# Seven normalisation phases that begin with one quad, late weight loads on GpSimd's queue, and every third low part from batch 40 on made by GpSimd

### What is the reference?

```python
def _ada_gcn(xn, weight, bias):              # xn: (N=512, B=64, L=128)
    x_norm = xn / jnp.maximum(jnp.linalg.norm(xn, axis=-1, keepdims=True), 1e-12)
    mean_sim = jnp.einsum('nbl,mbl->nm', x_norm, x_norm) / B       # 512 x 512
    k = max(int(N * 0.3), 1)
    _, idx = jax.lax.top_k(mean_sim, k + 1)
    ...                                       # mask of the k nearest, without self
    A = jnp.where(mask, mean_sim, 0)
    deg = A.sum(axis=0)
    dinv = jnp.where(deg > 0, jax.lax.rsqrt(deg), 0)
    An = dinv[:, None] * A * dinv[None, :]
    return jnp.einsum('sd,sbl->dbl', An, jnp.einsum('nbl,lo->nbo', xn, weight)) + bias

x = _layernorm(x + _L0_gnn_ref(x, adj, L0_gnn_bias), axis=-1)      # the change is here
x = _layernorm(x + _L1_gnn_ref(x, adj, adj, L1_gnn_bias), axis=-1)
x = _layernorm(x + _L2_gnn_ref(x, adj, W_lang, W_grav, W_V, W_O, gate_logit, log_sigma), axis=-1)
x = _layernorm(x + _L3_gnn_ref(x, adj, L3_gnn_bias), axis=-1)
```

### What does the change do?

- The phases are of 1, 2, 2, 3, 3, 2 and 3 quads instead of 2, 2, 2, 3, 3 and 4. The square inside the chain of the norms goes from VectorE to ScalarE. The squares shared with VectorE are those of quads 0 and 2, and row sums, squares, clamps, refinements and stores stand at other batches.
- The products for `mix.lang` are made one before and three after the row sums of quads 1 and 2, and their high and low parts are made in three portions, with the first two units between them on VectorE.
- The rows of batches 30 to 35 are spread by GpSimd's queue too (`BY_POOL` 36 instead of 30). The loads of `wo`, `wg` and `wv` go from SyncE's queue, where they stood among the rows of batches 36 to 47, to GpSimd's, beside its batches 40, 44 and 52.
- From batch 40 on GpSimd makes the low part of every third batch (eight of them: 40, 43, ... 61), and then the `partition_all_reduce` of the greatest norm.
- GpSimd's preparation of the second layer's bias (`tokens.on_pool`) goes from this block to the end of GpSimd's part of `neighbours`.

```diff
@@ -250,11 +250,11 @@
         self.k.nc.scalar.activation(self.root, self.d, ACT.Ln).then_inc(self.root_r, 1)
         act.wait_ge(self.root_r, 1)
         self.k.nc.scalar.activation(self.rn, self.root, ACT.Exp, scale=-0.5).then_inc(self.chain, 1)
+        act.wait_ge(self.chain, 1)
+        self.k.nc.scalar.activation(self.root, self.rn, ACT.Square).then_inc(self.chain, 1)
 
     def refine(self, dve):
         nc, d, root, rn = self.k.nc, self.d, self.root, self.rn
-        dve.wait_ge(self.chain, 1)
-        nc.vector.tensor_tensor(root, rn, rn, ALU.mult).then_inc(self.chain, 1)
         dve.wait_ge(self.chain, 2)
         nc.vector.scalar_tensor_tensor(root, d, -0.5 * S_RN, root, ALU.mult, ALU.mult).then_inc(self.chain, 1)
         dve.wait_ge(self.chain, 3)
@@ -343,6 +343,21 @@
             pieces.append((slice((d + 1) * P, N), self.regions[d][:, P:], scale))
         return pieces
 
+    def hi_of(self, act, ds, done):
+        act.wait_ge(self.scale_r, 1)
+        act.wait_ge(self.prod, done)
+        for d in ds:
+            for cs, src, scale in self.scaled_pieces(d):
+                last = self.k.nc.scalar.activation(self.at(self.hi, d, cs), src, ACT.Copy, scale=scale)
+            last.then_inc(self.hi_r, 1)
+
+    def lo_of(self, dve, ds, done):
+        dve.wait_ge(self.hi_r, done)
+        for d in ds:
+            for cs, src, scale in self.scaled_pieces(d):
+                self.k.nc.vector.scalar_tensor_tensor(self.at(self.lo, d, cs), src, scale, self.at(self.hi, d, cs), ALU.mult,
+                                                      ALU.subtract).then_inc(self.lo_r, 1)
+
     def hi_direct(self, act):
         act.wait_ge(self.scale_r, 1)
         for d in range(C):
@@ -458,6 +473,7 @@
         self.rn_in = [k.sem(f"rn_in{r}") for r in range(ring)]
         self.unit_ready, self.hi_ready, self.lo_ready, self.gram_done = (k.sem(n) for n in (
             "unit_ready", "hi_ready", "lo_ready", "gram_done"))
+        self.lo_by_pool = k.sem("lo_by_pool")
         self.gmax_all, self.top_r, self.top_root, self.weights_r = (k.sem(n) for n in (
             "gmax_all", "top_ready", "top_root", "weights_chain"))
 
@@ -473,11 +489,30 @@
         need(queue, self.unit_ready, b - self.ring + 1)
         queue.dma_start(self.rnb[b % self.ring], self.k.rn_rows[b].partition_broadcast(P)).then_inc(landed[b % self.ring], 16)
 
+    def on_pool(self, b):
+
+        return self.layer == 0 and b >= 40 and b % 3 == 1
+
+    def lows_done(self, eng, b):
+        if self.layer != 0:
+            return need(eng, self.lo_ready, b + 1)
+        pool = sum(self.on_pool(i) for i in range(b + 1))
+        need(eng, self.lo_ready, b + 1 - pool)
+        need(eng, self.lo_by_pool, pool)
+
+    def lo_on_pool(self, pool, b):
+        r = b % self.R
+        pool.wait_ge(self.hi_ready, b + 1)
+        pool.wait_ge(self.gram_done, b - self.R + 1)
+        self.k.nc.gpsimd.tensor_tensor(self.lo[:, r, :], self.unit[:, r, :], self.hi[:, r, :],
+                                       ALU.subtract).then_inc(self.lo_by_pool, 1)
+
     def unit_of(self, dve, b, landed, nth):
         r = b % self.R
         dve.wait_ge(landed[b % self.ring], nth * 16)
         need(dve, self.hi_ready, b - self.R + 1)
-        need(dve, self.lo_ready, b - self.R + 1)
+        if b >= self.R:
+            self.lows_done(dve, b - self.R)
         self.k.nc.vector.tensor_tensor(self.unit[:, r, :], self.k.X[:, b, :], self.rnb[b % self.ring],
                                        ALU.mult).then_inc(self.unit_ready, 1)
 
@@ -513,7 +548,7 @@
 
     def gram(self, pe, base, r, first=False, final=False):
         nc, hi, lo, pair, diag = self.k.nc, self.hi, self.lo, self.pair, self.diag
-        pe.wait_ge(self.lo_ready, base + r + 1)
+        self.lows_done(pe, base + r)
         pe.wait_ge(self.hi_ready, base + r + 1)
         for i in range(C):
             stat = hi[:, r, i * P:(i + 1) * P]
@@ -551,7 +586,7 @@
         self.k.nc.scalar.activation(self.k.s(TMP_B), self.k.s(TMP_A), ACT.Sqrt).then_inc(self.top_root, 1)
 
 
-PHASES = (2, 2, 2, 3, 3, 4)
+PHASES = (1, 2, 2, 3, 3, 2, 3)
 CHUNKS = B // 4
 
 
@@ -568,14 +603,14 @@
     mx, mxall, chain, tops = k.sem("adj_max"), k.sem("adj_max_all"), k.sem("dve_chain"), k.sem("greatest_lengths")
     tokens.ident_r = consts
     sq_act, sq_dve, sums, b1_in, w2_r = (k.sem(n) for n in ("sq_on_act", "sq_on_dve", "sums", "b1_in", "w2_ready"))
-    SHARED = 2
-    ROW_SUMS_BEFORE = {0: 4, 1: 5, 5: 6, 7: 7, 10: 8, 15: 9, 17: 10, 20: 11, 25: 12, 28: 13, 29: 14, 32: 15}
-    SQUARES_BEFORE = {1: (5,), 2: (5,), 3: (6,), 5: (6,), 6: (7,), 7: (7,), 9: (8,), 10: (8,), 13: (9,), 15: (9,), 16: (10,),
-                      17: (10,), 20: (11, 11), 23: (12,), 25: (12,), 26: (13,), 28: (13, 14), 29: (14,), 31: (15,), 32: (15,)}
-    CLAMP_BEFORE = {5: 2, 13: 3, 23: 4, 36: 5}
-    REFINE_BEFORE = {1: 1, 7: 2, 16: 3, 25: 4, 38: 5}
-    STORE_BEFORE = {7: 1, 12: 2, 20: 3}
-    BY_POOL = 30
+    SHARED = (0, 2)
+    ROW_SUMS_BEFORE = {2: 4, 5: 5, 7: 6, 11: 7, 14: 8, 18: 9, 22: 10, 25: 11, 29: 12, 33: 13, 36: 14, 39: 15}
+    SQUARES_BEFORE = {1: 4, 2: 4, 3: 5, 4: 5, 5: 6, 6: 6, 9: 7, 10: 7, 12: 8, 13: 8, 16: 9, 17: 9, 20: 10, 21: 10, 23: 11, 24: 11,
+                      27: 12, 28: 12, 31: 13, 32: 13, 34: 14, 35: 14, 37: 15, 38: 15}
+    CLAMP_BEFORE = {5: 2, 15: 3, 26: 4, 33: 5, 43: 6}
+    REFINE_BEFORE = {7: 2, 17: 3, 28: 4, 35: 5, 45: 6}
+    STORE_BEFORE = {4: 1, 9: 2, 18: 3, 30: 4}
+    BY_POOL = 36
     LAG = 2
     with ExitStack() as ctx:
         late_rows = k.sb(ctx, "late_rows", [P, 2, N])
@@ -607,15 +642,17 @@
 
         def squares_on_vector(dve, q, js):
             dve.wait_ge(x_in[q], 16)
+            need(dve, sums, 4 * (q - 1))
             for j in js:
                 nc.vector.tensor_tensor(squares[q % 2][j], k.X[:, 4 * q + j, :], k.X[:, 4 * q + j, :],
                                         ALU.mult).then_inc(sq_dve, 1)
 
         def row_sums(pe, q):
             phase, i = phase_of[q], row_of[q]
-            pe.wait_ge(sq_act, 2 * min(q + 1, SHARED) + 4 * max(q + 1 - SHARED, 0))
-            if q < SHARED:
-                pe.wait_ge(sq_dve, 2 * (q + 1))
+            by_dve = 2 * sum(shared <= q for shared in SHARED)
+            pe.wait_ge(sq_act, 4 * (q + 1) - by_dve)
+            if q in SHARED:
+                pe.wait_ge(sq_dve, by_dve)
             if q == phase.quads[0] and i > 0:
                 pe.wait_ge(phases[phases.index(phase) - 2].clamped, 1)
             for j in range(4):
@@ -642,17 +679,6 @@
                         sp.dma_start(tokens.b1b[:], tokens.b1.partition_broadcast(P)).then_inc(b1_in, 16)
                 for b in range(BY_POOL, B):
                     sim.spread_row(sp, b, phase_of[b // 4].stored[b // 4], by_sync)
-                    if 36 <= b < 40:
-                        sp.wait_ge(mix.lang.prod, C)
-                        mix.load_rows(sp, "wo", mix.a, b - 36)
-                    if b == 47:
-                        for phase in phases[-2:]:
-                            for q in phase.quads:
-                                sp.wait_ge(phase.stored[q], 16)
-                        sp.wait_ge(tops, 2)
-                        mix.load_value_weights(sp, ops)
-                        sp.wait_ge(sums, B)
-                        mix.load(sp, "wg", mix.b)
 
             @block.gpsimd
             def _(pool):
@@ -673,28 +699,43 @@
                     if b in STORE_BEFORE:
                         phases[STORE_BEFORE[b]].store(pool)
                     sim.spread_row(pool, b, phase_of[b // 4].stored[b // 4], sim.rn_in)
-                for phase in phases[-2:]:
-                    phase.store(pool)
-                tokens.on_pool(k, pool, w2_r, b1_in)
-                pool.wait_ge(tops, 3)
+                phases[-2].store(pool)
+                pool.wait_ge(mix.lang.prod, C)
+                for c in range(C):
+                    mix.load_rows(pool, "wo", mix.a, c)
+                for b in range(B):
+                    if sim.on_pool(b):
+                        sim.lo_on_pool(pool, b)
+                    if b == 44:
+                        phases[-1].store(pool)
+                        pool.wait_ge(sums, B)
+                        mix.load(pool, "wg", mix.b)
+                    if b == 52:
+                        for phase in phases:
+                            for q in phase.quads:
+                                pool.wait_ge(phase.stored[q], 16)
+                        pool.wait_ge(tops, 3)
+                        mix.load_value_weights(pool, ops)
                 pool.partition_all_reduce(k.s(NSQ_MAX), k.s(NSQ_MAX), P, RMAX).then_inc(sim.gmax_all, 1)
 
             @block.scalar
             def _(act):
                 k.load_tables(act, LN_AND_EXP)
-                for q in range(2):
-                    squares_on_act(act, q, range(2))
+                squares_on_act(act, 0, range(2))
                 phases[0].take_root(act)
```

(63 more changed lines are left out.)

### What did one profiled run look like?

How to read it: one execution, slowest core, us unless ns; L and a number is a source line. 1 busy time by engine, 2 the same in 40 slices (tenths; PEclk the granted TensorE clock), 3 DMA queues, 4 the chain that set the end, 5 groups by cost and what they waited for, 6 DMA issues and landing times. The chain is left out here.

```text
span 1359.1 us, 28402 instructions
## 1 busy us (share of the span) xinstructions
PE 1284.0 (94%) x8796; PEld 718.1 (53%) x8826; DVE 1063.5 (78%) x2170; ACT 813.5 (60%) x1357; POOL 506.7 (37%) x827
## 2 busy tenths in 40 slices
PE   4997979999999999999999999999988987999998
PEld 2444545555555455555555555555544566455554
DVE  4877788888888868888888888888889877356665
ACT  4763536777777734555555555555534646577776
POOL 1415416778888811222222222222211010344443
PEclk9998989999999999999999999999999998999999
DMA  9955100100000012222222222222234420222222
GB/s 333 365 189 188 54 1 1 32 0 0 0 0 0 1 32 40 40 39 40 39 39 39 39 39 39 41 42 42 40 113 146 157 93 1 78 86 84 78 77 93
DMA packets 121383, 93.79 MB, mean 69 GB/s; under 512 B 88032, under 2 KB 88160, under 8 KB 121312
## 3 DMA queue, kind: packets, MB, share of 16 engines
q1 hardware_dynamic: 118400, 84.89, 21.9%
q0 software_dynamic: 2912, 8.00, 1.6%
HBM read 54.86 MB, written 17.04 MB: 53 GB/s over the span
## 5 line engine op out<-in xcount | busy, mean ns | idle before, releaser
L2408 POOL TENSOR_TENSOR sq_lo<-sq,sq_hi 128x512 f16<-128x512 f32 x56 | 64.7, 1156 | 131.1 <-ACT sq_hi L2057 131.1
L520 PE MATMUL work<-unit_lo,unit_hi 128*128 128x512 f16 x256 | 91.4, 388 | 12.5 <-DVE unit_lo L498 12.5
L1288 PE MATMUL work<-an_h,xwh 128*128 128x512 f16 x256 | 97.7, 382 | 2.6 <-DVE an_l L1171 2.6
L520 PE MATMUL work<-tg_l,tg_h 128*128 128x512 f16 x256 | 89.4, 384 | 8.9 <-DVE gs L2225 3.5
L1289 PE MATMUL work<-an_l,xwh 128*128 128x512 f16 x256 | 97.7, 382 | 0.0
L1290 PE MATMUL work<-an_h,xwl 128*128 128x512 f16 x256 | 97.5, 381 | 0.0
L2039 PE MATMUL work<-m_h,xT 128*128 128x512 f16 x256 | 97.0, 379 | 0.0
L2040 PE MATMUL work<-m_l,xT 128*128 128x512 f16 x256 | 97.0, 379 | 0.0
L2041 PE MATMUL work<-m_h,xT 128*128 128x512 f16 x256 | 97.0, 379 | 0.0
L1242 POOL TENSOR_TENSOR x_all<-x_all,t 128x512 f32 (+1 forms) x64 | 81.3, 1270 | 9.6 <-ACT t L1124 6.2
L1110 ACT ACTIVATE yh<-x_all,rstd 128x512 f16 (+1 forms) x64 | 46.2, 722 | 52.9 <-POOL rstd L1261 51.1
(11 more groups left out here) (529 smaller groups left out, 4460.6 us busy)
## 6 DMA issues: line engine op xcount, KB each, us to landing
x_all<-in_x_dram SPq DMA_DIRECT2D x16, 1024.0 KB, 17.9
xT<-rn_rows SPq DMA_DIRECT2D x64, 256.0 KB, 3.7
out_dram<-x_all SPq DMA_DIRECT2D x64, 256.0 KB, 2.0
tl<-rn_rows SPq DMA_DIRECT2D x28, 256.0 KB, 3.4
tl<-rn_rows POOLq DMA_DIRECT2D x24, 256.0 KB, 5.8
fifth_row<-rn_rows POOLq DMA_DIRECT2D x6, 256.0 KB, 5.9
fifth_row<-rn_rows SPq DMA_DIRECT2D x6, 256.0 KB, 3.2
weights_a<-in_L_gnn_W_lang_dram SPq DMA_DIRECT2D x1, 1024.0 KB, 9.6
```

What stands on the lines that cost most here:

```text
L520: nc.tensor.matmul(pair[i][:], stat, lo[:, r, :], start=first, stop=False, skip_group_check=True)
L1288: nc.tensor.matmul(po[r][:], wh[:, r, cs], an_h[:, c, :], start=(c == 0), stop=False)
L2408: pool.tensor_tensor(sq_lo[:, j, :], sq[:], sq_hi[:, j, :], ALU.subtract).then_inc(sq_l, 1)
```

### How long did it take before?

| | us |
|---|---|
| median of 3 runs (lowest to highest) | 1361.93 (1361.59 to 1363.23) |
| the profiled execution, its time | 1361.26 |
| its span | 1359.1 |
| TensorE busy | 1284.0 (94%) |
| VectorE busy | 1063.5 (78%) |
| ScalarE busy | 813.5 (60%) |
| GpSimd busy | 506.7 (37%) |

### Faster or slower?

The kernel now needs 0.82% more time.

The changed kernel took 1374.68 us (median of 5 runs, 1370.09 to 1377.31) beside 1362.08 us for the kernel before. The ratio is 1.0082, with a 95% interval of 1.007 to 1.0094: slower by 11.2 us (9.5 to 12.8). The profiled execution took 1374.68 us, its span is 1373.0 us, 13.9 us more than before.

A forecast was written before the change was run, and what follows sets the result against it. In the first 156 us TensorE's grams set the pace, losing time to a late start and waits for VectorE, which waits for rows of norms. Sum: -7 - 1 - 6 + 5 + 1 = -8 us, so 1354 us, from 1345 to 1364.

The forecast's parts named there:

- The weight loads: VectorE's 6.70 us wait for row 48, behind the loads on SyncE's queue: about 7 us go, all on the path.
- smaller waits: Added to the gain from putting the weight loads on another queue: 1 us.
- The start: One-quad first clamp some 5 us sooner, language product in portions, first gram about 30 us: 6 us, if second phase's rows follow.
- GpSimd's tail: Reduction now follows batch 61's low part; with VectorE's weights it ends 2 to 10 us after the last gram; 5 us taken.
- The first low part: GpSimd's first low part may start late by up to 7.47 us; most is slack, 1 us taken.
- Low parts taken from VectorE are off the path: Moving low parts frees VectorE eight times 0.6 us, off the path, since TensorE is slower per batch.
- The bias work is hidden: Bias work leaves GpSimd's part here and should be hidden behind the search in the next block.
- The strongest case against: Full tail 10 us, late first low part 6 us, bias work outlasting next block by 4 us: 1368 us; slower 0.15.

### Why was the prediction wrong?

It forecast 1354 us, faster by 8 us, in the range 1345 to 1364; the changed kernel took 1374.68 us, slower by 11.2 us. The main cause: every third low part on GpSimd to the end of the stage costs 13.6 us, and the new schedule of phases, row sums and stores costs 5.6 us, against a gain of 8.0 us from the moved weight loads. These are differences of measured kernels: the kernel before with the loads (and the bias work) moved alone took 1355.70 us, 8.0 us less than before; with the low parts on GpSimd as well 1370.33 us, 13.6 us more than that; and the changed kernel is another 5.6 us above it. At the start of the next block the traces show the same signs: 5.5 us sooner, 11.1 us later, 3.6 us later. In the sum the prediction had +6 us for the low parts (5 for the tail, 1 for the first one) and -6 us for the new start; these two steps failed, by 7.6 and 11.6 us.

- **The weight loads, 7 us and 1 us for smaller waits: right.** The 6.70 us wait of VectorE for the row of batch 48, issued behind the loads in SyncE's queue, was on the path. With the loads on GpSimd's queue it was gone, and the kernel took 8.0 us less.
- **The start, 6 us: this step failed, through its condition.** The prediction said that a first phase of one quad brings the first gram to about 30 us, and that the gain counts "if the second phase's rows follow in time". The first gram did start at 30.94 us instead of 35.92. The rows did not follow: VectorE waited 7.16 us for the row of batch 4, the first of the second phase, and the gram of batch 2 started at 40.55 us instead of 41.55. One of the 5 us was left by then. Nothing of the earlier start reached the end: with no low parts on GpSimd and three stores moved back, the new schedule was 8.3 us faster than the kernel before, and the old schedule with the loads moved 8.0 us.
- **The stores in GpSimd's queue: not in the sum at all, and 6 to 10 us.** The diff shows them: a store before row 9 whose norms VectorE refines at batch 7, before row 18 with norms of batch 17, before row 30 with norms of batch 28. Before the change the distances were six, five and four batches (1 to 7, 7 to 12, 16 to 20). The rows have five buffers, so the queue comes to a row when VectorE has taken the one five batches ahead of it, and a store one or two batches behind its refinement is reached too early. The queue issues in order, so rows whose norms were stored long ago stood behind a store that wasn't ready: 10.54 us for the first of them, and VectorE waited 5.25, 4.33 and 3.34 us for rows 9, 18 and 30. With these stores moved to rows 12, 20 and 32 and nothing else changed the kernel took 1365.18 us, 10.2 us less; with no low parts on GpSimd the same move won 6.0 us (1353.80 against 1360.53 us). Part of the waits then appears at the first rows of the phases (5.19 us at row 12, 2.87 us at row 20), so the short lead of the phases is real too. The Trainium skill, Perfetto Trace Analysis, section "Tensor Engine Instruction (MATMUL, LD_WEIGHTS)", says that GpSimd, like VectorE and ScalarE, is a strict FIFO; the trace agrees, with a DMA issue held 10.54 us at the head of the queue and the ready row behind it.
- **GpSimd's tail, 5 us: the term was named and mis-sized.** The prediction let the reduction and VectorE's weights end between 2 and 10 us behind the last gram and took 5. They ended 2.0 us behind it (161.15 against 159.19 us); what the term lacked is the 4.05 us between VectorE's last work and the next block, so that this block began 6.0 us behind the gram, 5.7 us more than before. That the 6.0 us are near the 5 us is luck, as two errors cancel. By runs, with the last low part at batch 49 instead of 61, and so with four low parts fewer on GpSimd, the kernel took 10.0 us less. So the tail is between 5.7 and 10.0 us; what makes up the difference wasn't found. The 8.78 us that the trace of before gave the reduction were no guide: it is listed with 0.38 us here. The 5.93 us ahead of it were real, and the last low part itself took 2.18 us.
- **The first low part, 1 us: mis-sized.** The 7.47 us of idle time seen before another operation did come, as 7.68 us, when the low parts were put into the kernel before: there VectorE stood 4.88 us, and the gram of batch 40 started at 120.05 us, against 114.06 us without low parts (1.5 of these 6.0 us were there from the first gram on). In the changed kernel most of it was hidden, since the grams were late anyway: the low part of batch 40 started 3.8 us after its high part was ready. With four low parts left on GpSimd the kernel was 3.5 us slower than with none.
- **Low parts taken from VectorE are off the path: right that nothing was won, but it was a cost.** GpSimd's low part took 1.15 to 2.18 us against 0.69 us on VectorE, and beside it VectorE's own operations of the same kind took up to 1.66 us (a unit at 120.24 us) and 2.44 us (a low part at 128.31 us). The Trainium skill, SBUF — State Buffer, section "Who interferes with whom", says that a VectorE instruction with two SBUF inputs contends with a GpSimd one that reads SBUF; the trace agrees by these lengths.
- **The bias work is hidden: missed by about 1.5 us.** It didn't outlast its block: it ended at 195.85 us in the changed kernel, VectorE's last work of that block at 204.4 us. But beside it VectorE's search ran slower: operations that took 0.19 us each before took 1.02 and 0.64 us, and VectorE lost 1.5 us there (1.4 us in the kernel before with the loads and the bias work moved). No run tried the bias work alone.
- **The strongest case against** was the full tail, a late first low part and bias work that outlasts its block, for 1368 us. It had the tail and the first low part, and lacked the order of the stores.

Not explained by the change: the profiled executions of the two kernels run in parallel from 221 to about 1050 us, and then the changed kernel's loses 3.2 us, 2.5 of them where the last layer's first products run. In two stretches of 10 us there (from 1147.5 us before, from 1160.2 us after) the granted clock is 0.67 and 0.85, against 0.84 and 0.92 before. The kernel with three stores moved back shows 0.67 and 0.84 there and took 1365.18 us, so this doesn't make the difference between those two; against the kernel before it can be up to 3 of the 11.2 us. Why some executions have it stays open. The 4.05 us between VectorE's end and the next block, which begins 0.3 us behind the last gram where TensorE ends last, were not taken apart either.

### What carries over to other kernels?

In an engine's queue, a DMA issue that waits holds back every ready one behind it: here 10.54 us. Place it as late as its own consumer allows, and compare with the batch at which its source is made and with how far the queue runs ahead (five rows here). When a stage's last short step moves behind other work on the same engine, read its price from that engine's idle time ahead of it, and from when the block can end, not from the engine's share of the span. Work that ends well inside a block can still slow the engine it runs beside, as the bias work did here by 1.5 us. Judge parts of a combined change one by one: here one part won 8.0 us, and the two others lost 19 us.

### What did the runs show of the hardware?

The second `partition_all_reduce` of the first stage had idle time ahead of it that the profile lays to nothing where GpSimd had done arithmetic since the first one: 6.46 us before the change, 5.93 us after it, and 9.37 us with four low parts. It had none where only DMA issues lay between (0.50 us long at 135.11 us, right behind an issue, with no low parts on GpSimd). A query of its line in the changed kernel shows what else is there: two configuration instructions at 153.9 us, absent in the kernel without low parts.

```profile
L719 POOLq MODIFY_POOL_CONFIG  x2: 8/10/13, 153.9 to 153.9; - x2
L719 POOL PARTITION_ALL_REDUCE scalars<-scalars x1: 377/377/377, 159.6 to 159.6; - x1
```

The Trainium skill, GPSIMD Engine Reference, section "Instruction dispatch", gives 5.95 us for the first call of a freshly loaded kernel behind such an instruction; the trace agrees in size (5.93 us), and here it is the program's second reduction that has it, while the first stands at 12.96 us. In the kernel before with the low parts added, a gap of 7.68 us stands ahead of the first plain subtraction on GpSimd, where only DMA issues lie between it and the first reduction.

The listed length of this reduction is no measure of its work: 8.78 us before, 0.38 us after, for the same operation.
